# A two-layer gated transformer on one core: the setup ahead of the first round written anew

## The edit

The loads get semaphores of their own, and are issued in another order: context, x, Wkv, the five rows of vectors, the gate and up weights, the other small ones, the down weights, Wq and Wp. PE waits for the context alone. The fills of zeros go from DVE to POOL. k is quantised in two halves of 1024 columns, its bf16 parts are written by ACT straight into a stack for all blocks (`cast_k`), and DVE makes only the remainders (`rest_k`). ACT writes the 16-bit gate and up weights, ACT and POOL scale the down weights. Only the k and v columns of the attention weights are split in high and low. The row maxima of block 0 stand between the projections of v and k, v's two halves are quantised between them. Block 0's feed-forward and query come ahead of block 1's exponent scores; k's transposes stand among them, and all go through one bank pair.

```diff
-        k1 = view(scratch, 8192, [P, NB, D], BF16)
-        k2 = view(scratch, 12288, [P, NB, D], BF16)
-        kst = view(scratch, 16384, [P, 2, H, 64], BF16)
+        kst = view(scratch, 8192, [P, NB, H, 64], BF16)
         kT_flat = sb("kT_flat", [P, NPAIR * T // 2])
         kT = view(kT_flat, 0, [P, NPAIR, T], BF16)
-        vf = view(scratch, 20480, [P, KC, T])
...
-            sp.dma_start(cs[:, :, :], ctx.rearrange("b s d -> s b d")).then_inc(in_x, 16)
+            sp.dma_start(cs[:, :, :], ctx.rearrange("b s d -> s b d")).then_inc(in_ctx, 16)
             sp.dma_start(xs[:, :, :], x.rearrange("b s d -> s b d")).then_inc(in_x, 16)
...
-            sp.dma_start(wattn[:, :, D:3 * D], Wkv.rearrange("(k p) n -> p k n", p=P)).then_inc(in_attn, 16)
-            sp.dma_start(wattn[:, :, 0:D], Wq.rearrange("(k p) n -> p k n", p=P)).then_inc(in_attn, 16)
-            sp.dma_start(wattn[:, :, 3 * D:4 * D], Wp.rearrange("(k p) n -> p k n", p=P)).then_inc(in_attn, 16)
-            for dst, src in small:
+            assert len(small) == NROWS + NSMALL
+            sp.dma_start(wattn[:, :, WKV], Wkv.rearrange("(k p) n -> p k n", p=P)).then_inc(in_kv, 16)
+            for dst, src in small[:NROWS]:
+                sp.dma_start(dst, src).then_inc(in_rows, 16)
+            sp.dma_start(wffn[:, 0:KC * F].rearrange("p (k f) -> p k f", k=KC),
+                         gate_w.rearrange("(k p) n -> p k n", p=P)).then_inc(in_gate_up, 16)
+            sp.dma_start(wffn[:, KC * F:2 * KC * F].rearrange("p (k f) -> p k f", k=KC),
+                         up_w.rearrange("(k p) n -> p k n", p=P)).then_inc(in_gate_up, 16)
+            for dst, src in small[NROWS:]:
                 sp.dma_start(dst, src).then_inc(in_small, 16)
-            sp.dma_start(wffn[:, 0:KC * F].rearrange("p (k f) -> p k f", k=KC),
-                         gate_w.rearrange("(k p) n -> p k n", p=P)).then_inc(in_ffn, 16)
-            sp.dma_start(wffn[:, KC * F:2 * KC * F].rearrange("p (k f) -> p k f", k=KC),
-                         up_w.rearrange("(k p) n -> p k n", p=P)).then_inc(in_ffn, 16)
             sp.dma_start(wffn[:, 2 * KC * F:].rearrange("p (t d) -> p t d", t=FT),
-                         down_w.rearrange("(t p) n -> p t n", p=P)).then_inc(in_ffn, 16)
+                         down_w.rearrange("(t p) n -> p t n", p=P)).then_inc(in_down, 16)
+            sp.dma_start(wattn[:, :, 0:D], Wq.rearrange("(k p) n -> p k n", p=P)).then_inc(in_qp, 16)
+            sp.dma_start(wattn[:, :, 3 * D:4 * D], Wp.rearrange("(k p) n -> p k n", p=P)).then_inc(in_qp, 16)
...
+            nc.gpsimd.memset(msb[:, :, :], 0.0)
+            nc.gpsimd.memset(vT[:, :, :, :], 0.0)
+            nc.gpsimd.memset(kst[:, :, :, :], 0.0)
+            nc.gpsimd.memset(qst[:, :, :], 0.0)
+            nc.gpsimd.memset(qT[:, :, :, :], 0.0).then_inc(cleared, 1)
...
             root(1, 0)
+
+            pool.wait_ge(wd_scaled, 1)
+            pool.wait_ge(down_gates, 1)
+            nc.gpsimd.tensor_tensor(wd[:, :, :], wd[:, :, :], dsb[:, :].unsqueeze(1).to_broadcast([P, FT, D]),
+                                    ALU.mult).then_inc(wd_ready, 1)
             mask_all(1, qmh, qh, q_high_masked)
             root(0, 1)
             mask_all(1, qml, ql, q_low_masked)
             root(0, 2)
             root(2, 0)
+            pool.wait_ge(k_stacked, 2)
+            nc.gpsimd.memset(zero[:, :, :], 0.0).then_inc(y_zero, 1)
             mask_all(2, qmh, qh, q_high_masked)
             root(1, 1)
-            pool.wait_ge(k_stacked, NB // 2)
-            nc.gpsimd.memset(zero[:, :, :], 0.0).then_inc(y_zero, 1)
             body(0, True, True, True, True)
...
-            pe.wait_ge(consts_dve, 1)
-            pe.wait_ge(in_small, 16 * NSMALL)
...
+            def turn_k(n):
+                pe.wait_ge(k_stacked, n // KB + 1)
+                if n >= 2:
+                    pe.wait_ge(k_placed, n - 1)
+                else:
+                    pe.wait_ge(kv_placed, n + 1)
+                for c in range(NPAIR):
+                    last = nc.tensor.transpose(sb16[0][:, n % 2, c, :],
+                                               kst[:, n, 2 * c:2 * c + 2, :].rearrange("p a b -> p (a b)"),
+                                               identb[:, :])
+                last.then_inc(k_turned, 1)
+
+            def turn_v(c):
+                pe.wait_ge(v_rounded, c + 1)
+                for i in range(NB):
+                    last = nc.tensor.transpose(sb16[0][:, c, i, :], vq[:, c, i * P:(i + 1) * P], identb[:, :])
+                last.then_inc(v_turned, 1)
+
+            def make_v(c):
                 cols = slice(2 * D + c * P, 2 * D + (c + 1) * P)
                 for t in range(2):
                     tok = slice(t * 512, (t + 1) * 512)
@@ -976,9 +999,8 @@
                                     [wal[:, k, cols] for k in range(KC)], [cth[:, k, tok] for k in range(KC)],
                                     [ctl[:, k, tok] for k in range(KC)])
                 last.then_inc(setup_filled[c], 1)
-            turn_max(0)
-
-            for u in range(2):
+
+            def make_k(u):
                 pe.wait_ge(v_biased, u + 1)
                 for i in range(NB // 2):
                     tok = slice((u * (NB // 2) + i) * P, (u * (NB // 2) + i + 1) * P)
@@ -986,56 +1008,75 @@
                                     [ctl[:, k, tok] for k in range(KC)], [wah[:, k, WK] for k in range(KC)],
                                     [wal[:, k, WK] for k in range(KC)])
                 last.then_inc(setup_filled[u], 1)
+
+            pe.wait_ge(in_ctx, 16)
+            for u in range(2):
+                for i in range(NB // 2):
+                    for k in range(KC):
+                        last = nc.tensor.transpose(slot[u][:, (k * (NB // 2) + i) * P:][:, 0:P],
+                                                   cs[:, u * (NB // 2) + i, k * P:(k + 1) * P], identf[:, :])
+                last.then_inc(setup_filled[u], 1)
+            for u in range(3):
+                scores_max(0, u, ahead_a[0])
+            pe.wait_ge(in_rows, 16 * NROWS)
+            nc.tensor.transpose(mbank[:, 0:NV], rows[0:NV, :], identf[0:NV, 0:NV]).then_inc(vecs_turned, 1)
+            pe.wait_ge(attn_w_lo, 1)
+            pe.wait_ge(ctx_lo, 2)
+            make_v(0)
+            for u in range(3, 6):
+                scores_max(0, u, ahead_a[0])
+            make_v(1)
+            for u in range(6, NU):
+                scores_max(0, u, ahead_a[0])
+            make_k(0)
+            make_k(1)
+            pe.wait_ge(vecs_ready, 1)
+            turn_ctx(0)
+            turn_max(0)
             for u in range(NU):
                 scores_exp(0, u, ahead_a[0])
             columns_a(0, 0)
             columns_a(0, 1)
-
-            for n in range(NB // 2):
-                u = n % 2
-                pe.wait_ge(k_stacked, n + 1)
-                if n >= 2:
-
-                    pe.wait_ge(k_placed, n - 1)
-                for i in range(2):
-                    for c in range(NPAIR):
-                        last = nc.tensor.transpose(
-                            sb16[u][:, i, c, :],
-                            kst[:, i, 2 * c:2 * c + 2, :].rearrange("p a b -> p (a b)"), identb[:, :])
-                last.then_inc(setup_filled[u], 1)
-
-            pe.wait_ge(v_rounded, 1)
-            pe.wait_ge(z_read, 1)
+            pe.wait_ge(k_read, 2)
             for c in range(KC):
-                for i in range(NB):
-                    last = nc.tensor.transpose(tb16[c][:, i, :], vq[:, c, i * P:(i + 1) * P], identb[:, :])
-                last.then_inc(v_turned, 1)
-            pe.wait_ge(ffn_w16, 1)
-            pe.wait_ge(kv_placed, KC)
-            pe.wait_ge(k_placed, NB // 2)
-
-
-            for u in range(NU):
+                turn_v(c)
+            for u in range(3):
                 scores_max(1, u, ahead_a[1])
             turn_x(0, 1, "ffn")
-            for u in range(FU):
-                ffn_up(0, u, ahead_ffn[u])
+            pe.wait_ge(ffn_w16, 1)
+            ffn_up(0, 0)
+            ffn_up(0, 1)
+            for u in range(3, 5):
+                scores_max(1, u, ahead_a[1])
+            ffn_up(0, 2)
             turn_ctx(1)
+            scores_max(1, 5, ahead_a[1])
+            turn_k(0)
+            turn_k(1)
+            pe.wait_ge(wd_ready, 1)
+            pe.wait_ge(vT_ready, 2)
+            ffn_down(0)
+            for u in range(6, NU):
+                scores_max(1, u, ahead_a[1])
+            turn_k(2)
+            turn_k(3)
+            pe.wait_ge(down_read, 1)
             turn_max(1)
-            for u in range(NU // 2):
-                scores_exp(1, u, ahead_a[1])
             pe.wait_ge(mT_ready, 2)
-            ffn_down(0)
-            for u in range(NU // 2, NU):
-                scores_exp(1, u, ahead_a[1])
             turn_x(0, 2, "q")
+            pe.wait_ge(in_small, 16 * NSMALL)
+            pe.wait_ge(in_qp, 32)
             queries(0)
-            pe.wait_ge(ffn_read, FU)
```

(309 more changed lines are left out.)

45 lines of the change are left out of this document (22 added, 23 removed).

## The program it belongs to

```python
x = x + tanh(g_xattn[0]) * gamma * attention8(layernorm(x), ctx, ctx)
gate = silu((layernorm(x) @ fp8(gate_w)) * gate_scale)
up   = (layernorm(x) @ fp8(up_w)) * up_scale
x = x + tanh(g_ffn[0]) * ((gate * up) @ fp8(down_w)) * down_scale
q = fq_sym((layernorm(x) @ Wq + bq) / 4, axis=-1)     # max|.| / 127 of each head
k, v = split(ctx @ Wkv + bkv); k = fq_sym(k, axis=-1); v = fq_sym(v, axis=tokens)
a = fq_unsigned(softmax(q @ k.T))                      # all 1024 tokens of ctx
x = x + tanh(g_xattn[1]) * ((a @ v) @ Wp + bp)
x = x + tanh(g_ffn[1]) * experts_top3(layernorm(x))    # 12 experts, 256 -> 640 -> 256
```

## The kernel as it stood

| | |
|---|---|
| median of three runs | 767.12 us |
| profiled execution | 764.11 us |
| its span | 762.3 us |
| PE busy | 588.1 us (77%) |
| DVE busy | 538.2 us (71%) |
| ACT busy | 410.2 us (54%) |
| POOL busy | 265.4 us (35%) |
| mean granted clock of PE | 0.903 of full |

### Profiler output for the unedited kernel

One profiled execution on the slowest core, in us unless ns is written; L12 is line 12 of the kernel. 1 busy time (PEld: TensorE's weight loads), 2 busy tenths in 40 slices (PEclk: granted clock), 3 DMA queues, 4 the chain that ended last, 5 costly groups with the idle time before them and its releaser, 6 DMA issues.

```text
span 762.3 us, 15410 instructions
## 1 busy us (share of the span) xinstructions
PE 588.1 (77%) x5511; PEld 417.7 (55%) x5511; DVE 538.2 (71%) x1087; ACT 410.2 (54%) x750; POOL 265.4 (35%) x431
## 2 busy tenths in 40 slices
PE   0793397788897988988979888852399989988924
PEld 0453253545555555455555565541298879877814
DVE  4586814867787777577876577646599989989803
ACT  0344122686566666656675677740377668666600
POOL 4000402414233143142341212110437687877530
PEclk9996568999999999799999999985599999999975
DMA  6300000734434333243343545842658898999442
GB/s 212 115 2 0 1 0 2 153 76 92 84 85 103 70 89 87 65 101 85 83 105 70 92 111 119 139 91 67 201 161 212 240 237 243 243 250 230 114 66 84
DMA packets 176410, 87.21 MB, mean 114 GB/s; under 512 B 139082, under 2 KB 168225, under 8 KB 176353
## 3 DMA queue, kind: packets, MB, share of 16 engines
q1 hardware_dynamic: 167521, 74.41, 37.4%
q0 software_dynamic: 8832, 12.06, 8.8%
HBM read 43.46 MB, written 9.44 MB: 69 GB/s over the span
## 4 chain that ended last, share of the span: by engine, by line
PE 27%; DVE 20%; issue 13%; POOL 12%; ACT 10%; DMA 10%; DVEq 4%; SPq 2%; POOLq 1%; ACTq 0%
DMA ysum<-stage,scratch 7%; POOL ysum L669 6%; ACT p16f L1252 5%; DVE nmx L1542 5%; PE slot L830 4%; PE mbank L802 3%; DVEq L1853 3%; PE obank L928 2%; POOL th_flat L660 2%; POOL qm_flat L589 2%; PE tbank L760 2%; ACT qT L1238 2%; PE slot L698 2%; PE tbank L772 2%; PE tbank L757 1%
## 5 line engine op out<-in xcount | busy, mean ns | idle before, releaser
L1542 DVE TENSOR_REDUCE nmx<-slot 128x1 f32<-128x1024 f32 x128 | 155.8, 1220 | 60.8 <-PE slot L830 60.0
L1252 ACT ACTIVATE p16f<-slot,nb,qsc 128x1024 f16<-128x1024 f32 x128 | 154.0, 1203 | 68.2 <-POOL nb L609 68.0
L609 POOL TENSOR_SCALAR nb<-nmx,qsc 128x1 f32<-128x1 f32 x128 | 34.0, 266 | 222.4 <-DVE nmx L1542 210.2
L669 POOL DMA_INDIRECT ysum<-stage,scratch x46 | 81.5, 1771 | 43.2 <-DMA ysum<-stage,scratch 19.9
L830 PE MATMUL slot<-kT_flat,qT 128*128 128x512 bf16 x256 | 79.1, 392 | 11.9 <-ACT p16f L1252 11.0
L577 POOL TENSOR_TENSOR rstd<-ve,neg_half 128x1 f32<-128x1 f32 x32 | 17.6, 549 | 148.8 <-DVE ve L1457 127.3
L928 PE MATMUL obank<-wah_flat 128*128 128x256 f16 x466 | 61.2, 272 | 0.0
L1380 ACT ACTIVATE ex_flat<-slot,scratch 128x256 f32<-128x256 f32 x115 | 55.3, 481 | 3.2 <-PE slot L698 3.2
L1358 ACT ACTIVATE stage<-obank 128x1024 f16<-128x1024 f16 x23 | 23.5, 1023 | 56.0 <-PE obank L1084 56.0
L841 PEld LDWEIGHTS obank<-vint,scratch 128*128 128x128 f16 x1024 | 41.9, 96 | 18.3 <-DMA scratch<-p16f 4.2
L841 PE MATMUL obank<-vint,scratch 128*128 128x16 f16 x1024 | 44.9, 170 | 4.0 <-DMA scratch<-p16f 4.0
(11 more groups left out here) (333 smaller groups left out, 1464.0 us busy)
## 6 DMA issues: line engine op xcount, KB each, us to landing
scratch<-in_L_ffn_w_dram SPq DMA_DIRECT2D x46, 640.0 KB, 5.8
scratch<-p16f SPq DMA_TRANSPOSE x128, 2.7
cs_flat<-in_ctx_dram SPq DMA_DIRECT2D x1, 1024.0 KB, 5.9
xs<-in_x_dram SPq DMA_DIRECT2D x1, 1024.0 KB, 8.4
ysum<-scratch SPq DMA_DIRECT2D x1, 1024.0 KB, 4.6
xrows<-xr SPq DMA_DIRECT2D x8, 128.0 KB, 2.0
cs_flat<-ysum SPq DMA_DIRECT2D x2, 512.0 KB, 4.3
out_dram<-qm_flat SPq DMA_DIRECT2D x8, 128.0 KB, 1.9
```

Source lines behind the costliest of these rows:

```text
L669: nc.gpsimd.indirect_dma_start(out=ysum[:, :], out_offset=bass.IndirectOffsetOnAxis(ap=row_i[:, h, i:i + 1], axis=0), in_=ysb[i % 2][:, h, ...
L1252: fn(p16[:, s % NP, :], slot[s % 2][:, :], ACT.Exp, scale=qsc[:, s:s + 1], bias=nb[:, s:s + 1], accum_out=sm[:, s:s + 1]).then_inc(exp_rea ...
L1542: nc.vector.tensor_reduce(nmx[:, s:s + 1], slot[s % 2][:, :], op=ALU.max, axis=AX.X, negate=True).then_inc(negmax_ready, 1)
```

## Expected

One serial setup chain, carried by VectorE after PE's wait for loads, was taken to delay the first round; rounds unchanged. 36 us gained by the split, - 13 + 8 after it, net 31 to 32: predicted 735 us, range 727 to 746.

## On the chip

Change in run time: -2.9%.

The changed kernel took 747.87 us in the median of four runs (740.19 to 748.08), the kernel before 767.61 us in four; the ratio is 0.9714, with a 95% interval of 0.9654 to 0.9774. The profiled execution took 740.19 us, at the fast end, with a span of 738.4 us against 762.3; the other three and one more lie between 747.11 and 748.08. How the 8 us between these executions come about isn't shown by one profile. Executions more than 1.5% above the fastest of their kernel are left out of all whole times and ratios, here one each of four experiments (763.33, 745.78, 776.11 and 754.7 us), and of these only that of 745.78 us, of the kernel with idle matmuls, was profiled and is read for its setup.

The account below looks back on a forecast made before the run.

Parts of the forecast that it names:

- PE starts on the context alone: Setup's start: PE no longer waits for the last small load at 20.2 us; about 12 us earlier.
- VectorE gives up casts, copies and waits: Setup before block 1's split: VectorE sheds weight and k work and waits for PE; split near 49 instead of 85.
- About 13 us are given back and 8 come back: After the split: k's remaining work about 5 and exponent scores about 8 lost; down projection and POOL fill regain 8.
- the price of block 1's exponent scores behind the query: Between block 0's query and round 0: block 1's exponent scores now come behind the query, about 8 us more.
- The clock: PE in the setup, fed in short pieces: clock uncertain, half speed between 60 and 90 us before; no size given.
- The strongest way to the other side: ACT and POOL become the setup's chain, first rounds run at 1.2 GHz: about 770 us; chance of slower 0.02.
- 31 to 32 us: Whole setup: the net by which the first round starts earlier, 36 - 13 + 8.

## Afterwards

### Why the prediction was right in the sum and wrong in its parts

The main cause of the measured outcome (a ratio of 0.9714, 21.9 us of 767.1; the medians of four differ by 19.7) is that the first of the eight rounds starts 20.1 us earlier: its first row maximum stands at 112.24 us instead of 132.36, in profiled executions whose spans differ by 23.9. The other 3.8 us lie behind that mark and have no explanation. The setup ahead of block 1's split (VectorE splitting block 1's normalised row) became 31 us shorter; part of that was lost behind block 0's query, where PE runs at half its clock. The early start of PE is shown by a run; most of VectorE's share is read from the two traces.

1. "PE starts on the context alone, worth about 12 us." Right in kind and nearly in size. The first projection of v came 9.7 us earlier (22.11 for 31.81). With the wait for all small loads put back, the split came 10.3 us later, the first maximum 7.7 and the whole kernel took 751.75 us instead of 741.83. It is the one part whose effect also shows in the whole time.

2. "VectorE gives up casts, copies and waits, together 24 us more, so that block 1's split starts near 49 instead of 85." It started at 54.59. From the first projection of v to the split the stretch shrank from 53.68 to 32.48 us: 10.3 us less work of VectorE and 10.9 us less in which it wasn't busy. Before, it wasn't busy in 15.9 us, 8.0 of them waits for the projections of k and 5.9 waits for k's transposes; 5.1 are left, 3.0 of them one wait. Run evidence there is only for the offload to ACT and POOL: with the casts and the feed-forward weights back on VectorE the split came 4.8 us later and the query 5.2. This is less than the 9 to 12 us that I expected of that kernel. The remaining 16 us of the shrinking are read from the two traces and were not isolated by a run; in part k's later remainders were only moved behind the split.

3. The missing 5 us at the split. The prediction put no price on the fills of zeros that POOL took over. POOL's fill of k's stack took 6.92 us, and VectorE's comparison of 8 columns beside it 6.92 us instead of 0.23. With the three large fills moved behind block 0's masks the projections of v came 6.1 us earlier, but a later operation of VectorE was held for 6.64 us instead of 0.75 and the split didn't move. So the fills cost VectorE's chain about 6 us at both places. That they are the missing 5 us is an estimate from these rows; no kernel was run that keeps them off VectorE's work. The Trainium skill, SBUF — State Buffer, section "Who interferes with whom", says that VectorE in its two-port modes, which its scalar operations can enter, and GpSimd share a port pair; whoever issues first has it for the whole instruction and the other one blocks fully. These rows agree (6.92 beside 6.92 us), and so does its exception for reductions, one of which took its usual 1.21 us beside the moved fill. That the held operation waits for the fills behind the first one too is shown by this trace alone.

4. "About 13 us are given back and 8 come back, net 5 lost from the split to round 0." The two parts went much further apart, 9.9 us gained up to the query (27.27 for 37.21 us) and 20.7 lost behind it (30.38 for 9.66), net 10.8 lost. This was the step that failed, and its failing term is the price of block 1's exponent scores behind the query (eight units of eight matmuls each), put at 8 us. The eight units took 16 us, all but the first 1.7 us of it at a granted clock of 0.50 (1.2 GHz), and the sums behind them were slow as well. Two kernels show the same stretch at 1.00 (2.4 GHz): with idle matmuls ahead, and with the casts back on VectorE, it took 22.00 us in each, against 30.38 in the changed kernel and 32.29 in the same kernel with plain copies in its rounds, from which those two were made. So 8.4 of the 20.7 us lost behind the query are the clock's, and 12.3 are the order's, units and sums now standing between query and round (the stretch of 9.66 us before had itself a mean clock of 0.82). From the split to round 0 these two kernels took 52.6 and 50.4 us, against 46.9 before: 5.7 and 3.5 lost, around the forecast's 5. The net was right for a PE at full clock behind the query, and the clock made it 10.8. The term for the units was too small by itself: at full clock they took 10.4 us, 2.4 over it. The kernel before showed that price already; its last four units, at full clock, took 5.2 us:

```profile
113.04 0.27 PE L757 MATMUL slot<-qm_flat,kh 128*128 128x256 f16 x1
117.97 0.28 PE L760 MATMUL slot<-mT,sel 32*128 32x256 bf16 x1
```

5. The clock. I named it as uncertain and put no price on it. In the changed kernel PE was busy in about half of the time from 54.59 to 81.86 us (14.22 of 27.27). The granted clock was 0.50 from 58.6 to 68.2 us and 1.00 from there to 88.9; then it fell, while PE was working without a gap, and came back at 109.4. With idle matmuls from 61 to 90 us it stayed up. But the kernel with the casts back on VectorE had it up from 74 us as well, with PE busy in 15.29 of 28.36 us ahead. And two kernels that give PE the same instructions up to 60 us as the one with plain copies had the clock at 0.50 from 38.9 to 59 us, where that one had it at 1.00, behind a stretch in which PE was busy in 15.5 of 16.8 us. So in these traces sparse feeding ahead was neither needed for a fall nor enough for one, and what starts one stays open. That PE's clock follows how busy it has been is what the Trainium skill, TensorE: Matmul & The Clock Gate, section "What's actually happening", says; the stretch with idle matmuls agrees, the fall at 38.9 us doesn't. Since each kernel has one profile, part of the 8.4 us may be the luck of an execution.

6. The strongest way to the other side, ACT and POOL as the new chain and a setup as long as before, did not come. Relieved of the casts, ACT did not make the query come earlier; it came 5.2 us later.

7. Putting block 1's exponent scores back ahead of the query changed the first maximum by 0.3 us (114.50 for 114.21), with the units at 0.50 in both but for 1.3 us. That part of the change, undone alone, neither helped nor hurt in these two profiles.

The point of 735 us was too low: the split missed by 5 us and the net behind it by 6 more, so that of 31 to 32 us 20 came. The range of 727 to 746 holds 745.2 us, which is the ratio times the 767.12 us that stood before, but only just: the median of the four executions, 747.87 us, lies above it. That the sum came out inside is in part luck, since it hangs on the 3.8 us behind the first maximum and on which executions were fast. Part of the difference between executions of the same kernel (740.19 to 748.08 us in the changed one) has no explanation here.

### What to carry to other kernels

Work that is moved off the critical chain must be priced where it lands: eight score units put behind the query cost 16 us at the lower clock and 10 at the higher, not 8, and four of them in the trace before (5.2 us) told the latter. When a chain is rearranged, compare the marks of each stretch and not only the end; here 41 us gained at one mark were 20 at the next. Before a difference is put down to an edit by way of the clock, compare the clock in a stretch that the edit doesn't touch: here it differed there too. And a fill on POOL isn't free because POOL is idle: ask which VectorE operations start beside it.

### What the runs showed of the hardware

- A GpSimd fill of 128x8192 bf16 took 6.92 us and one of 128x2048 f32 1.81 us: 0.84 and 0.88 ns for each element of a partition. 2048 elements of bf16 took 1.80 to 1.94 us, as long as 2048 of f32.
- A VectorE scalar operation that started 0.03 us after such a fill ended with it, though it has 8 columns (6.92 us instead of 0.23); one that started 3.5 us after it was held for its rest and for the two smaller fills behind it (6.64 us instead of 0.75). A reduction (1.21 us) and a scalar operation on one column (0.15 us) beside the same fill were not held.
- The granted clock fell during unbroken work of PE: from 88.9 to 109.4 us PE was busy in 19.8 of 20.5 us and stood at 0.50. The same 171 matmuls with their waits took 32.29 and 22.00 us in two kernels that differ only ahead of them.
- With the same instructions on PE the granted clock can be at either level: from 45 to 50 us it was 1.00 in one kernel and 0.50 in two others that are the same up to 60 us, and block 1's split came 1.1 us later in those two (53.93 for 55.01 and 55.02).
